# Ten layer norms of a decoder: centre and transpose beside the power, scale afterwards

**Profile.** One profiled execution on the slowest core, in us unless ns is written; L12 is line 12 of the kernel. 1 busy time (PEld: TensorE's weight loads), 2 busy tenths in 40 slices (PEclk: granted clock), 3 DMA queues, 4 the chain that ended last, 5 costly groups with the idle time before them and its releaser, 6 DMA issues.

```text
span 191.9 us, 4053 instructions; the slowest of 8 cores (189.2 to 191.9 us)
## 1 busy us (share of the span) xinstructions
PE 170.1 (89%) x1579; PEld 149.0 (78%) x1579; DVE 96.1 (50%) x260; ACT 86.1 (45%) x234; POOL 71.0 (37%) x114
## 2 busy tenths in 40 slices
PE   5899789595999898999898888799989999988994
PEld 5678689593668687999885678699869988877994
DVE  1385750795059325569339998360446435243122
ACT  3123057240504343757477995014385732205661
POOL 7220200168934771496100764599523010023000
PEclk9999999998799669999999999999999999999999
DMA  5899999799999200000000000499100000000000
GB/s 95 210 267 338 349 256 284 281 324 343 348 366 331 82 0 3 0 0 3 2 0 3 0 2 0 140 307 359 75 0 0 3 0 3 2 0 3 0 0 14
DMA packets 6315, 23.00 MB, mean 120 GB/s; under 512 B 1113, under 2 KB 2073, under 8 KB 5785
## 3 DMA queue, kind: packets, MB, share of 16 engines
q1 hardware_dynamic: 6297, 22.76, 37.3%
HBM read 22.69 MB, written 0.07 MB: 119 GB/s over the span
## 4 chain that ended last, share of the span: by engine, by line
PE 57%; ACT 7%; DVE 6%; POOL 4%; issue 2%; DVEq 0%; POOLq 0%; ACTq 0%
PE banks L597 10%; PE banks L584 10%; PE banks L250 6%; PE banks L132 3%; ACT arena L859 3%; PE banks L424 2%; PE banks L1148 2%; PE banks L1037 2%; ACT arena L1171 2%; POOL arena L164 1%; PE banks L204 1%; PE banks L1138 1%; ACT arena L209 1%; PE banks L395 1%; PE banks L800 1%
## 5 line engine op out<-in xcount | busy, mean ns | idle before, releaser
L622 ACT ACTIVATE arena<-banks,arena 128x128 f32<-128x128 f32 x118 | 33.7, 370 | 19.2 <-PE banks L584 19.2
L597 PE MATMUL banks<-arena 128*128 128x128 f32 x236 | 32.6, 278 | 2.2 <-DVE arena L649 2.0
L584 PE MATMUL banks<-arena 128*128 128x128 f32 x236 | 31.7, 277 | 0.1
L597 PEld LDWEIGHTS banks<-arena 128*128 128x128 f32 x236 | 29.2, 192 | 3.1 <-DVE arena L649 2.2
L584 PEld LDWEIGHTS banks<-arena 128*128 128x128 f32 x236 | 28.8, 192 | 0.4 <-ACT arena L209 0.3
L164 POOL TENSOR_TENSOR arena<-arena 128x1 f32<-128x1 f32 x15 | 8.3, 556 | 55.3 <-DVE arena L154 34.4
L132 PE MATMUL banks<-arena 128*128 128x128 f32 x146 | 22.1, 295 | 2.3 <-POOL arena L1838 2.3
L132 PEld LDWEIGHTS banks<-arena 128*128 128x128 f32 x146 | 20.2, 211 | 2.5 <-POOL arena L1838 2.3
L649 DVE SCALAR_TENSOR_TENSOR arena<-banks,arena 128x128 f32<-128x128 f32 x32 | 11.2, 350 | 15.8 <-PE banks L597 15.2
L257 ACT ACTIVATE arena<-banks 128x512 f32<-128x512 f32 (+1 forms) x16 | 9.2, 599 | 16.9 <-PE banks L250 14.2
L250 PE MATMUL banks<-arena 128*128 128x128 f32 (+2 forms) x112 | 14.8, 294 | 0.0
(11 more groups left out here) (225 smaller groups left out, 272.3 us busy)
## 6 DMA issues: line engine op xcount, KB each, us to landing
arena<-in_relu SPq DMA_DIRECT2D x8, 512.0 KB, 12.4
arena<-in_gelu SPq DMA_DIRECT2D x8, 512.0 KB, 18.8
arena<-in_gate SPq DMA_DIRECT2D x8, 512.0 KB, 9.2
arena<-in_cross SPq DMA_DIRECT2D x1, 3072.0 KB, 23.7
arena<-in_bit SPq DMA_DIRECT2D x2, 1152.0 KB, 21.4
arena<-in_mamba SPq DMA_DIRECT2D x1, 1600.0 KB, 23.2
arena<-in_l SPq DMA_DIRECT2D x3, 256.0 KB, 5.1
arena<-in_wide SPq DMA_DIRECT2D x1, 718.0 KB, 8.6
```

What stands on the lines that cost most here:

```text
L584: m = pe.matmul(self.hidden_bank(n, c), self.w1(n, c), k.xnT, start=True, stop=True)
L597: m = pe.matmul(self.slot(n), k.hT[n % 2][:, c, :], self.w2(n, c), start=c == 0 and self.kind != "dense", stop=c == self.nf - 1)
L622: act.activation(k.hT[n % 2][:, c, :], self.hidden_bank(n, c), self.func, bias=bias, scale=scale)\
```

**Starting point.**

| what | value |
|---|---|
| time, median of 2 runs | 192.79 us (192.65 to 192.93) |
| the profiled execution: its own time | 193.59 us |
| its span, slowest core (core 4) | 191.9 us |
| spans of the eight cores | 189.2 to 191.9 us |
| mean granted clock, median of die 0 and die 1 | 0.991 and 0.982 |
| TensorE busy | 170.1 us (89%) |
| VectorE busy | 96.1 us (50%) |
| ScalarE busy | 86.1 us (45%) |
| GpSimd busy | 71.0 us (37%) |
| GpSimd's power, 15 times | 8.3 us, mean 556 ns |

**Task.**

```python
def _layernorm(x, axis=-1, eps=1e-05):
    m = jnp.mean(x, axis=axis, keepdims=True)
    v = jnp.var(x, axis=axis, keepdims=True)
    return (x - m) / jnp.sqrt(v + eps)

x = x + _L0_attn_ref(_layernorm(x, axis=-1), ...)
x = x + _L0_xattn_ref(_layernorm(x, axis=-1), ...)
x = x + _L0_ffn_ref(_layernorm(x, axis=-1), ...)
...
```

**Patch.** In ten of the norms (`late=True`) VectorE only centres the rows, without the scale, and copies x afterwards. TensorE transposes the centred rows, and then multiplies the scales, broadcast along a row of the weights, with the identity, which gives a tile whose every row holds the scales of the 128 tokens. ScalarE copies the transpose to a new tile, and VectorE multiplies it with the spread scales into the tile that the sublayer reads. The other norms stay as they were.

```diff
@@ -136,8 +136,10 @@
-    def __init__(self, k, src=None, again=False, eps=LN_EPS, makes_xn=True, keep=False):
+    def __init__(self, k, src=None, again=False, eps=LN_EPS, makes_xn=True, keep=False, late=False):
+        self.late, self.kept = late, k.semaphore_share("x_kept", 1 if keep and late else 0)
         self.k, self.src, self.again, self.eps, self.keep = k, k.x if src is None else src, again, eps, keep
         self.var_ready, self.rstd_ready = k.semaphore_share("var_ready", 1), k.semaphore_share("rstd_ready", 1)
         self.xn_ready = k.semaphore_share("xn_ready", 1 if makes_xn else 0)
@@ -155,13 +157,19 @@
         total.then_inc(self.var_ready.sem, 1)
         if not self.again:
             dve.wait_ge(*self.var_ready.upto(1))
-        if self.keep:
+        if self.keep and not self.late:
             c.step(dve.tensor_copy(k.x, self.src))
     def power(self, pool):
         k = self.k
         pool.wait_ge(*self.var_ready.upto(1))
         pool.tensor_tensor(k.rstd, k.var_eps if self.again else k.mv[:, 1:2], k.minus_half, ALU.pow).then_inc(self.rstd_ready.sem, 1)
+    def centre(self, dve):
+        k = self.k
+        dve.tensor_scalar(k.xn, self.src, k.mv[:, 0:1], None, ALU.subtract).then_inc(self.xn_ready.sem, 1)
+        if self.keep:
+            dve.tensor_copy(k.x, self.src).then_inc(self.kept.sem, 1)
     def normal(self, dve):
         k = self.k
@@ -208,6 +216,36 @@
         act.wait_ge(*self.turned.upto(1))
         act.activation(self.dst, k.ps[:, TURN, 0:P], ACT.Identity, scale=self.scale, bias=self.bias)\
             .then_inc(self.xT_ready.sem, 1)
+class LateTurn:
+    SPREAD = 4
+    def __init__(self, k, norm, scale=1.0, dst=None):
+        self.k, self.norm, self.scale, self.dst = k, norm, scale, k.xnT if dst is None else dst
+        self.turned, self.scales_spread, self.copied, self.xT_ready = \
+            (k.semaphore_share(n, 1) for n in ("x_turned", "rstd_spread", "centred_copied", "xnT_ready"))
+    def tensor(self, pe):
+        k = self.k
+        pe.wait_ge(*self.norm.xn_ready.upto(1))
+        pe.transpose(k.ps[:, TURN, 0:P], k.xn, k.ident).then_inc(self.turned.sem, 1)
+        pe.wait_ge(*self.norm.rstd_ready.upto(1))
+        pe.matmul(k.ps[:, self.SPREAD, 3 * P:4 * P], k.rstd.to_broadcast([P, P]), k.ident, start=True, stop=True).then_inc(self.scales_spread.sem, 1)
+    def scalar(self, act):
+        k = self.k
+        act.wait_ge(*self.turned.upto(1))
+        act.activation(k.centredT, k.ps[:, TURN, 0:P], ACT.Identity, scale=self.scale).then_inc(self.copied.sem, 1)
+    def vector(self, dve):
+        k = self.k
+        dve.wait_ge(*self.copied.upto(1))
+        dve.wait_ge(*self.scales_spread.upto(1))
+        dve.tensor_tensor(self.dst, k.centredT, k.ps[:, self.SPREAD, 3 * P:4 * P], ALU.mult).then_inc(self.xT_ready.sem, 1)
 class Softmax:
@@ -492,6 +530,7 @@
     def tensor(self, pe, n):
         k = self.k
+        pe.wait_ge(*self.turn.norm.kept.upto(1))
         pe.matmul(self.y, k.ident, k.x, start=True, stop=False)
         pe.wait_ge(*self.extra_ready.upto(n))
         pe.matmul(self.y, k.ident, self.extra, start=False, stop=False)
...
-    k.x, k.xn, k.xnT, k.xb, k.xb2, k.oT = (take(P) for _ in range(6))
+    k.x, k.xn, k.xnT, k.xb, k.xb2, k.oT, k.centredT = (take(P) for _ in range(7))
...
-        n1 = Norm(k, src=l0_attn.y, again=True, keep=True)
-        t1 = Turn(k, n1, scale=col("g_res0"))
+        n1 = Norm(k, src=l0_attn.y, again=True, keep=True, late=True)
+        t1 = LateTurn(k, n1, scale=col("g_res0"))
...
-        n14 = Norm(k, src=l3_cross.y, keep=True)
-        t14 = Turn(k, n14)
+        n14 = Norm(k, src=l3_cross.y, keep=True, late=True)
+        t14 = LateTurn(k, n14)
         l3_ffn = Experts(k, "gate", n14, t14, k.gate_w)
...
             t1.tensor(pe)
-            spin(k, pe, "n1b")
+            spin(k, pe, "n1b", 0)
             l0_cross.tensor(pe, 1)
...
             n14.stats(dve)
-            n14.normal(dve)
+            n14.centre(dve)
+            t14.vector(dve)
             l3_ffn.vector(dve)
...
             n9.power(pool)
-            pool.wait_ge(*n9.xn_ready.upto(1))
+            pool.wait_ge(*n9.kept.upto(1))
             l2_after.pool_bias(pool)
```

More of the change, by code:

```diff
@@ L1544, in decoder @@
         setup = k.setup = Setup(k)
-        n0 = Norm(k)
-        t0 = Turn(k, n0)
+        n0 = Norm(k, late=True)
+        t0 = LateTurn(k, n0)
         l0_attn = Attention(k, "rope", n0, t0)
-        n1 = Norm(k, src=l0_attn.y, again=True, keep=True)
-        t1 = Turn(k, n1, scale=col("g_res0"))
+        n1 = Norm(k, src=l0_attn.y, again=True, keep=True, late=True)
+        t1 = LateTurn(k, n1, scale=col("g_res0"))
         l0_cross = Depool(k, t1, k.l0_win, k.pooled0, setup.pooled_ready)
-        n2 = Norm(k, src=l0_cross.y, keep=True)
-        t2 = Turn(k, n2)
+        n2 = Norm(k, src=l0_cross.y, keep=True, late=True)
+        t2 = LateTurn(k, n2)
         l0_ffn = Experts(k, "relu", n2, t2, k.relu_w)
@@ L1561, in decoder @@
         l1_after = AfterNorm(k, l1_dense.slot(0), k.wide["ln2_g"], k.wide["ln2_b"], LN_EPS)
-        n6 = Norm(k)
-        t6 = Turn(k, n6, scale=0.25)
+        n6 = Norm(k, late=True)
+        t6 = LateTurn(k, n6, scale=0.25)
         l1_cross = Attention(k, "context", n6, t6)
-        n7 = Norm(k, src=l1_cross.y, keep=True)
-        t7 = Turn(k, n7)
+        n7 = Norm(k, src=l1_cross.y, keep=True, late=True)
+        t7 = LateTurn(k, n7)
         l1_ffn = Experts(k, "gelu", n7, t7, k.gelu_w)
-        n8 = Norm(k)
-        t8 = Turn(k, n8, dst=k.pad[:, 3:3 + S])
+        n8 = Norm(k, late=True)
+        t8 = LateTurn(k, n8, dst=k.pad[:, 3:3 + S])
         l2_mamba = Mamba(k, n8, t8)
-        n9 = Norm(k, src=l2_mamba.out, keep=True)
-        t9 = Turn(k, n9)
+        n9 = Norm(k, src=l2_mamba.out, keep=True, late=True)
+        t9 = LateTurn(k, n9)
         l2_cross = WideCross(k, t9)
@@ L1577, in decoder @@
         l2_ffn = Experts(k, "bit", n11, t11)
-        n12 = Norm(k)
-        t12 = Turn(k, n12)
+        n12 = Norm(k, late=True)
+        t12 = LateTurn(k, n12)
         l3_attn = Attention(k, "packed", n12, t12)
-        n13 = Norm(k, src=l3_attn.y, again=True, keep=True)
-        t13 = Turn(k, n13, scale=col("g_res3"))
+        n13 = Norm(k, src=l3_attn.y, again=True, keep=True, late=True)
+        t13 = LateTurn(k, n13, scale=col("g_res3"))
         l3_cross = Depool(k, t13, k.l3_win, k.pooled3, setup.pooled_ready)
-        n14 = Norm(k, src=l3_cross.y, keep=True)
-        t14 = Turn(k, n14)
+        n14 = Norm(k, src=l3_cross.y, keep=True, late=True)
+        t14 = LateTurn(k, n14)
         l3_ffn = Experts(k, "gate", n14, t14, k.gate_w)
@@ L1729, in _ @@
             n0.stats(dve)
-            n0.normal(dve)
+            n0.centre(dve)
+            t0.vector(dve)
             l0_attn.vector_keys(dve)
@@ L1735, in _ @@
             n1.stats(dve)
-            n1.normal(dve)
+            n1.centre(dve)
+            t1.vector(dve)
             setup.vector_pooled(dve)
@@ L1739, in _ @@
             n2.stats(dve)
-            n2.normal(dve)
+            n2.centre(dve)
+            t2.vector(dve)
             l0_ffn.vector(dve, beside_relu)
@@ L1752, in _ @@
             n6.stats(dve)
-            n6.normal(dve)
+            n6.centre(dve)
+            t6.vector(dve)
             l1_cross.vector_weights(dve)
@@ L1756, in _ @@
             n7.stats(dve)
-            n7.normal(dve)
+            n7.centre(dve)
+            t7.vector(dve)
             l1_ffn.vector(dve, beside_gelu)
             n8.stats(dve)
-            n8.normal(dve)
+            n8.centre(dve)
+            t8.vector(dve)
             l2_mamba.vector(dve)
             n9.stats(dve)
-            n9.normal(dve)
+            n9.centre(dve)
+            t9.vector(dve)
             l2_cross.vector(dve)
@@ L1769, in _ @@
             n12.stats(dve)
-            n12.normal(dve)
+            n12.centre(dve)
+            t12.vector(dve)
             l3_attn.vector_keys(dve)
@@ L1774, in _ @@
             n13.stats(dve)
-            n13.normal(dve)
+            n13.centre(dve)
+            t13.vector(dve)
             l3_cross.vector(dve)
             n14.stats(dve)
-            n14.normal(dve)
+            n14.centre(dve)
+            t14.vector(dve)
             l3_ffn.vector(dve)
```

**Estimate beforehand.** The prediction took the kernel to be bound by latency where the change acts, in chains of short operations waiting for each other. Ten norms at 0.27 us make 2.7 us; 192.8 less 2.7 gives 190.1 us, range 188.8 to 191.8.

**Effect.** The edit cost 0.85% of the run time.

The changed kernel takes 194.68 us (median of 11 runs, 193.75 to 195.31) against 193.0 us for the kernel before beside it. The ratio is 1.0085, with a 95% interval of 1.0063 to 1.0107: slower by 0.9%, where 1.4% faster was forecast.

A forecast was written before the change was run, and what follows sets the result against it.

The forecast's parts named there:

- The price of one norm: Last norm, aggregate to experts' first matmul: power leaves the chain, multiplication (0.30) and handover (0.04) join; 0.27 us won.
- Ten norms make 2.7 us.: All ten changed norms: the last norm's 0.27 us taken for each, 2.7 us won in all.
- TensorE has nothing but fillers: Between two stages at the changed norms: short operations wait for each other, and TensorE has only fillers to run.
- I expect the clock to hold.: Whole kernel: the fillers stay, so the clock was expected not to fall; no time was put down for it.
- The other side: Spread queued behind the transpose, or VectorE's two waits, cost 0.35 us more a norm: 193.6 us; slower by over 2%, 0.03.

**Why the prediction was wrong.**

The forecast gain did not come, since the win at one norm was multiplied by ten and only four of the ten won. A stage is the time from one norm's statistics to the next one's. By the stages at full clock n2 (by the time to its first matmul), n9, n13 and n14 won 0.21 to 0.30 us each, n1, n7, n8 and n12 lost 0.12 to 0.59, and n0 and n6 changed by 0.03 us or less. That makes 0.38 us lost in the first three, which stand ahead of a wait, and 0.06 us won in the other seven, instead of 2.7 won in all. The main cause of the loss that was measured, 194.68 us beside 193.0, lies in the first three norms. Changed alone, they took 194.67 us beside 193.23 (ratio 1.0066, interval 1.0040 to 1.0093), where all ten cost 0.85%; the six last norms alone took 193.27 us (0.9990, interval 0.9964 to 1.0015), and the one in the middle (n6) 193.69 us (1.0013, interval 0.9982 to 1.0044). About 0.4 us of what they cost alone comes from a stage that they do not touch (18.78 us instead of 18.41), and which takes 18.53 us in the changed kernel.

The traces show two things that go with the change of these three norms. The bit weights, for which VectorE waits some 6 us, land later: its first reduction of them starts at 35.75 us (median of 16 cores in two profiles) against 35.17 (32 cores in four profiles with these norms as before). All that follows is as much later: a core without half clock behind n3's statistics needs 143.5 to 143.6 us from there to the end in either kernel, and cores at a mean clock of 1.0 take 189.05 us (10 records) against 188.3 (21 records). And more cores stand at a clock of 0.982 or less, 46% in the changed kernel and 53% with these norms alone against 34%, of which the slowest of eight makes the time. A further 0.2 us lies outside the cores' spans: the time exceeds the slowest span by 1.94 us (median of 12 executions) and by 1.74 us before. With the bit weights loaded ahead of the first experts' weights, so that nothing waits for them, the kernel before and the changed one both took 188.4 us on cores at 0.991, but on 5 and 7 records, and with the norm behind delayed by a varying time. So that the loss goes by way of the landing is likely and not shown, and why these norms delay the landing stays open.

Point by point:

- **The price of one norm.** The prediction counted on 0.27 us at the last norm, from 1.81 us between aggregate and first matmul. It measured 1.61, so 0.20 was won; the handover from the spread of the scales to the product took 0.10 us and not 0.04. The stages of n9 and n13 won 0.21 and 0.30. Here the mechanism was right: the power went off the chain, the product came onto it.
- **"Ten norms make 2.7 us."** This step failed. It multiplied the price of a norm whose transpose waits for nothing but VectorE, on the premise that TensorE has nothing but fillers there. In n7, n8 and n12 fillers or set-up matmuls stand ahead of the transpose in TensorE's order, for about as long as the power took. So the transpose started little or no earlier (1.37 us after the aggregate in n8, before 1.38; 0.15 us earlier in n7 and 0.08 in n12), and the product of 0.29 us came on top: +0.12, +0.32 and +0.18 us in the stages of n7, n8 and n12. The Trainium skill's page "TensorE: Matmul & The Clock Gate", section "Architectural detail: the array is 16× 32×32, not 1× 128×128", says that TensorE's queue can pull a weight load ahead of running matmuls; the trace agrees: in n8 the transpose's weight load starts at 95.43 us, ahead of its matmul at 95.54 and of the end of the set-up matmuls' records at 95.70, and no matmul passes another. In n1 the transpose came 0.43 us earlier, but VectorE's own order costs more: the pooled rows, once made beside the transpose and ScalarE's copy, now wait behind the product, and the stage took 3.75 us instead of 3.16. In n6 the transpose came 0.61 us earlier, but ScalarE's copy of it stands behind another copy of its own (64.23 us, for 0.60, on core 3), so nothing was won. The six norms behind n6 together come to -0.09 us.
- **Norms that can't reach the end.** The prediction took no account of the wait for the bit weights. VectorE idles until about 35 us, and n3 starts 9.98 us after the reduction's start in either kernel, so n0, n1 and n2 could win nothing.
- **"I expect the clock to hold."** It did not: 46% of the cores' records stood at 0.982 or less after, 34% before. Where it falls matters as much. Between 36 and 44 us a stretch of half clock (1.2 GHz) of 3.4 us makes n3 0.15 us later, and the stage n3 to n4 gives that back (9.34 us instead of 9.48); in the two cores where it lasted 6.8 us n3 came 0.9 and 1.4 us later. Between 47 and 53 us 3.4 us of it cost about 1.5 us (n3 to n4 10.9 instead of 9.5); between 63 and 72 us 6.8 us of it cost about 2.5 us. In two profiles of the kernel before 8 of 16 cores had it in the cheap place, in the profiles of the changed kernel and of that with the three early norms 3 of 16. That this shift follows from the later landing is argued, not shown, and the counts are small.
- **The other side.** The way to a slower end that was named, 0.35 us more in every norm, is not what happened.

**What to carry to other kernels.**

Before a gain per norm is multiplied, look in each norm at what stands ahead of the freed instruction on its engine: fillers and set-up work that lasted as long as the old wait hold it until the old time. Then follow the time forward to the next wait for a load: what is saved ahead of such a wait is not won. And where the slowest of eight cores counts, look at the clock of all cores over many executions, since a stretch of half clock cost next to nothing in one place of this kernel and 2.5 us in another.

**What was not expected of the hardware.**

Stages that an edit does not touch can change. With only the first three norms changed, the stage n7 to n8 took 0.37 us longer on the eight cores, and with only n6 changed the stage n8 to n9 took 0.28 us longer. In both VectorE starts one instruction 0.41 or 0.42 us after the wait ahead of it has ended, where it is 0.05 at the same place in the kernel before, and 0.64 to 0.68 us behind that start an 8 KB instruction load of VectorE begins, on all eight cores. In the kernel before the same pair, 0.40 us and a load 0.66 us behind, stands at a product of the last attention (166.88 us on core 4). So the place moves with an edit made elsewhere; that the fetch of instructions is the reason is likely and not shown.

The later landing comes from a few packets. Of the 256 packets of the bit loads, 248 had ended by 33.60 and 33.67 us with the three early norms changed (medians of eight cores, in the changed kernel and with these norms alone) and by 33.44 to 33.66 us in four profiles with them as before; the last one ended at 34.91 and 35.40 us against 34.20 to 34.96 us. The Trainium skill's page "DMA: Bandwidth & Descriptors", section "Why a DMA increments its semaphore by 16 and not by 1", says that the engines which share a transfer finish independently and each adds to the semaphore on its own; the trace agrees, as VectorE's reduction starts only after the last of these packets. In one core a 16 KB instruction load of 0.94 us ends at 34.64 us, just as the last bit packet starts (34.62), which ends at 35.46. But nine instructions more on VectorE and four fillers more on TensorE, in the kernel before, left cores at a clock of about 0.99 where they were (189.6 and 189.95 us beside 189.7 and 189.9), with the reduction at 35.0 and 35.47 us, and neither moved the 16 KB load to where it stands in the changed kernel. So the instruction loads are not shown to be the cause, and not excluded.
